# Second attention: the first half of each batch's projected values copied from PSUM by ScalarE instead of VectorE

## The chip, the cores and the metric

One Trainium2 chip, one of its cores. The metric is the device time of one execution in microseconds (us), as the median of several runs. The engines are named as in the profile: PE is TensorE (PEld its weight loads), DVE is VectorE, ACT is ScalarE, POOL is GpSimd, SP is the queue that issues most transfers.

## What is computed

Two layers, each a LayerNorm, a cross attention with a residual, a LayerNorm and a mixture of eight experts with a residual, over 16 batches of 128 tokens of width 128. The change lies in the attention of the second layer. Cut to that:

```python
q = (Q @ wQ_w.T + wQ_b).reshape(N, -1, 16, 64).transpose(0, 2, 1, 3)
k = (K @ wK_w.T + wK_b).reshape(N, -1, 16, 64).transpose(0, 2, 1, 3)
v = (V @ wV_w.T + wV_b).reshape(N, -1, 16, 64).transpose(0, 2, 1, 3)
scores = einsum('bhqd,bhkd->bhqk', q, k) / 8
scores = where(attnMask[:, None], -10000.0, scores)
out = einsum('bhqk,bhkd->bhqd', softmax(scores, axis=-1), v)
x = x + out.transpose(0, 2, 1, 3).reshape(N, -1, 1024) @ wOut_w.T + wOut_b
```

Keys and queries of all batches are projected before this stage. The values `v` of a batch (128 rows, 16 heads x 64 = 1024 columns) are projected inside it, one batch ahead.

## The kernel before

Each engine runs its own written-out list of instructions, in order; semaphores tie the lists together. The stage of the change is `attend_and_mix_layer1`. On every engine it is a loop over slots; slot 4n + q belongs to quarter q (four heads) of batch n. `body(slot)` on each engine writes out what that engine does in a slot, and the order of its lines is the order of execution. Work on one quarter is spread over several slots:

- Slot 4n + q, DVE: `maximum` (L1877): masks the 128x512 scores of the quarter in PSUM (L1882) and takes their row maxima (L1887). The scores come from PE (`scores`, L1603), two quarters at a time, at q = 0 and q = 2.
- One slot later, ACT: `exponentials` (L1783), four ACTIVATEs of 128x128, each with a row sum. DVE: `invert` (L1890), the reciprocals of the sums, which waits for those exponentials. POOL: `probabilities` (L1552), the product of both, 128x512.
- Three slots later, PE: `turn` (L1617), four transposes into the PSUM tile `t_ps`; ACT: `copy_turned` (L1793), their copy to SBUF. Then at odd q PE: `mix` (L1625), probabilities by values into `o_ps`; ACT: `copy_out` (L1799). At q = 0 PE: `project` (L1640) for batch n-2, into the PSUM bank `v_ps`; DVE at q = 1: `residual` and the statistics of the next LayerNorm.

The values of batch n+1 are made in slots q = 2 and q = 3 of batch n. POOL cuts the batch's context columns into a high and a low part at q = 0 (`columns`, L1547, instructions L711 and L713). PE's `values` (L1591) makes one half of 512 columns in three passes (L718 to L720) into the one bank `v_ps`, half 0 at q = 2 and half 1 at q = 3; half 1 waits until half 0 has been copied out (semaphore `valued`), and in PE's list a `turn` stands between the two. DVE's `copy_values` (L1871) copies a half from `v_ps` to the SBUF tile `val`: half 0 at q = 2, behind `maximum` and `invert` of that slot, half 1 at q = 3 in the same place. `copy_values` of half 1 also waits for `mix` of batch n-1, which is the last reader of that part of `val`.

From batch 3 on the routing of the second mixture of experts runs inside the same slots, one segment of two batches at a time (`begins`, L1334, one segment every eight slots). A step of it on DVE comes after the lines above in its slot. In an even batch from 4 on, q = 2 ends with `below_largest` (L1921 to L1930, whose last instruction L1929 writes `r_away`), and q = 3 with `shares`. In an odd batch from 5 on, q = 0 ends with `largest`, q = 1 with `hits`, q = 2 with `gates` (L1959) and q = 3 with `normalise` and `positions`. On ACT a slot begins with `copy_xn` and `gate_exp` (L1816, the exponential of `r_away`) where they are due and ends with `copy_rows` (L1811). POOL scatters the rows of the segment before (L1533), four transfers in four slots.

So in slot q = 2 of a batch n, ACT does `copy_out` of batch n-1, `exponentials` of quarter 1 and `copy_turned` of quarter 3 of batch n-1; in slot q = 3 of an even batch it does `gate_exp` and then `exponentials` of quarter 2. `copy_rows` falls at q = 2 of an even batch, behind `copy_turned`.

After the slots, DVE makes the table of expert tiles, and a loop over 39 tiles follows, whose order and work the change does not touch.

Of the kernel before, what the change touches and what calls it, by code (L numbers as in the profile page):

```python
# [19 lines left out]
ACT = mybir.ActivationFunctionType  # L20
# [3 lines left out]
NB = 16  # L24
# [5 lines left out]
GT = GB * T  # L30
# [1308 lines left out]
def step_of(slot, k):  # L1339

    for s in range(NS):
        if begins(s) + k == slot:
            return s
    return None
# [5 lines left out]
def attend_and_mix_layer1(nc, io, keep, out):  # L1350


    with ExitStack() as ctx:
        def sb(n, shape, dt=F32):
            return ctx.enter_context(nc.sbuf_tensor(n, shape, dt))

        def sem(n):
            return nc.alloc_semaphore(n)
# [7 lines left out]
        val = sb("f_val", [P, 2, HD])  # L1366
# [10 lines left out]
        v_ps = ctx.enter_context(nc.psum_tensor("f_v", [P, GT], F32))  # L1377
        r_ps = ctx.enter_context(nc.psum_tensor("f_r", [P, GT], F32))
        filled = sem("f_filled")
        val_mm, valued = sem("f_val_mm"), sem("f_valued")  # L1380
        scored, masked, maxed, exped = sem("f_scored"), sem("f_masked"), sem("f_maxed"), sem("f_exped")
        inverted, probed, turned, probTed = sem("f_inverted"), sem("f_probed"), sem("f_turned"), sem("f_probTed")
        mixed, outTed, yed, x_done = sem("f_mixed"), sem("f_outTed"), sem("f_yed"), sem("f_x_done")
# [49 lines left out]
        def at_slot(i):  # L1433

            return (i // NQ, i // NQ % 2, i % NQ) if 0 <= i < SLOTS else None

        def slots(s):

            lo = s % 4 * SEG
            return slice(lo, lo + SEG)  # L1440

        def wait_sent(eng, s):

            if s >= 4:
                eng.wait_ge(sent[s % 4], 16 * 2 * SEG * (s // 4))

        with nc.Block() as block:
# [334 lines left out]
            @block.scalar  # L1782
            def _(a):  # L1783
                def exponentials(n, b, q):
                    a.wait_ge(maxed, n * NQ + (q + 1))
                    if n > 0:
                        a.wait_ge(probed, (n - 1) * NQ + (q + 1))
                    for j in range(HQ):
                        ins = a.activation(expd[:, q, j, :], s_ps[:, q, j, :], ACT.Exp,  # L1789
                                           bias=negmax[:, q, j:j + 1], accum_out=total[:, q, j:j + 1])  # L1790
                    ins.then_inc(exped, 1)

                def copy_turned(n, b, q):  # L1793
                    a.wait_ge(turned, n * NQ + (q + 1))
                    if n > 0:
                        a.wait_ge(mixed, 2 * n + (q // 2 - 1))
                    a.activation(probT[:, q, :, :], t_ps[:], ACT.Copy).then_inc(probTed, 1)

                def copy_out(n, half):  # L1799
                    a.wait_ge(mixed, 2 * n + half + 1)  # L1800
                    if n > 0:
                        a.wait_ge(yed, n)
                    a.activation(outT[:, half, :, :], o_ps[:], ACT.Copy).then_inc(outTed, 1)

                def copy_xn(s):
                    a.wait_ge(xn_turned, s + 1)
                    if s:
                        a.wait_ge(logits, s)
                    a.activation(xnT[:], r_ps[:, 0:SEG * T], ACT.Copy).then_inc(xnT_done, 1)

                def copy_rows(s):  # L1811
                    a.wait_ge(xn_done, SEG * s + SEG)
                    wait_sent(a, s)
                    a.activation(xrow[:, 1, slots(s), 0:D], xrow[:, 0, slots(s), 0:D], ACT.Copy).then_inc(xn_copied, 1)

                def gate_exp(s):  # L1816
                    a.wait_ge(away_done, s + 1)
                    a.activation(expg[:, s % 2, :, :], away[:, s % 2, :, :], ACT.Exp).then_inc(expg_done, 1)

                def body(slot):  # L1820
                    n, q = slot // NQ, slot % NQ
                    if step_of(slot, 4) is not None:
                        copy_xn(step_of(slot, 4))
                    if step_of(slot, 6) is not None:
                        gate_exp(step_of(slot, 6))
                    if q == 2 and 1 <= n <= NB:
                        copy_out(n - 1, 0)
                    if q == 0 and 2 <= n <= NB + 1:
                        copy_out(n - 2, 1)
                    if at_slot(slot - 1):  # L1830
                        exponentials(*at_slot(slot - 1))
                    if at_slot(slot - 3):
                        copy_turned(*at_slot(slot - 3))
                    if step_of(slot, 5) is not None:
                        copy_rows(step_of(slot, 5))

                for slot in range(LAST_SLOT):
                    body(slot)

                def copy_xT(i):  # L1840
                    a.wait_ge(x_turned, i + 1)
                    if i >= 2:
                        a.wait_ge(u_done, i - 1)
                    a.activation(xT[:, i % 2, :], x_ps[:, 0:P], ACT.Copy).then_inc(xT_done, 1)

                def copy_inner(i):
                    a.wait_ge(inner_turned, i + 1)
                    if i >= 2:
                        a.wait_ge(downed, i - 1)
                    a.activation(innerT[:, i % 2, :, :], hT_ps[i % 2][:], ACT.Copy).then_inc(innerT_done, 1)  # L1850

                a.wait_ge(yed, NB)
                a.wait_ge(probed, NB * NQ)
                copy_xT(0)
                copy_xT(1)
                for i in range(TILES + 1):
                    if i < TILES:
                        a.wait_ge(g_done, i + 1)
                        if i >= 2:
                            a.wait_ge(innered, i - 1)  # L1860
                        a.activation(relu[:, i % 2, :], g_ps[:, i % 2, :], ACT.Relu).then_inc(relued, 1)
                    if i + 2 < TILES:
                        copy_xT(i + 2)
                    if i >= 1:
                        copy_inner(i - 1)

            @block.vector
            def _(v):
                v.wait_ge(filled, 1)

                def copy_values(n, b, half):  # L1871
                    v.wait_ge(val_mm, 2 * n + half + 1)
                    if n >= 2:
                        v.wait_ge(mixed, 2 * n + half - 3)
                    v.tensor_copy(val[:, b, half * GT:half * GT + GT], v_ps[:]).then_inc(valued, 1)  # L1875

                def maximum(n, b, q):  # L1877
                    if q == 0:
                        batch.wait_loaded(v, n, b)
                    v.wait_ge(scored, n * NQ + (q + 1))  # L1880
                    v.memset(tick[:], 0.0)
                    v.copy_predicated(s_ps[:, q, :, :], mask[:, b, :].unsqueeze(1).broadcast_to([P, HQ, T]),  # L1882
                                      fill[:].unsqueeze(2).broadcast_to([P, HQ, T])).then_inc(masked, 1)
                    v.wait_ge(masked, n * NQ + (q + 1))
                    if n > 0:
                        v.wait_ge(exped, (n - 1) * NQ + (q + 1))
                    v.tensor_reduce(negmax[:, q, :], s_ps[:, q, :, :], AX.X, ALU.max,  # L1887
                                    negate=True).then_inc(maxed, 1)

                def invert(n, b, q):  # L1890
                    v.wait_ge(exped, n * NQ + (q + 1))
                    if n > 0:
                        v.wait_ge(probed, (n - 1) * NQ + (q + 1))
                    v.reciprocal(rtotal[:, q, :], total[:, q, :]).then_inc(inverted, 1)  # L1894

                def residual(n):
                    v.wait_ge(yed, n + 1)
                    v.tensor_tensor(x[:, n, :], x[:, n, :], v_ps[:, 0:D], ALU.add).then_inc(x_done, 1)
# [109 lines left out]
                def body(slot):  # L2008
                    n, q = slot // NQ, slot % NQ
                    if slot < SLOTS:  # L2010
                        maximum(n, n % 2, q)
                    if at_slot(slot - 1):
                        invert(*at_slot(slot - 1))
                    if q >= 2 and n + 1 < NB:
                        copy_values(n + 1, (n + 1) % 2, q - 2)
                    if q == 1 and 2 <= n < NB + 2:
                        residual(n - 2)
                        statistics(n - 2)
                    for k, step_k in ((2, normalise), (5, below_largest), (6, shares), (7, largest), (8, hits),
                                      (9, gates), (10, positions)):  # L2020
                        if step_of(slot, k) is not None:
                            step_k(step_of(slot, k))

                for slot in range(LAST_SLOT):
                    body(slot)
# [126 lines left out]
```

## Time and profile before

| | us |
|---|---|
| median of 3 runs | 803.33 (802.97 to 805.56) |
| the profiled execution | 803.41 |
| its span, first to last instruction | 801.7 |
| second attention with routing, in the span | 440 to 636 |
| end of the routing, table of tiles | 636 to 653 |
| loop over expert tiles, sums, output | 653 to 802 |

A row of the timeline has the start in us, the duration in us, engine, line, operation, what is written from what, and in brackets the idle time of the engine before it with the instruction that ended it. A row of the windows has a stretch, its length and the busy time of each engine in it with the number of instructions. Consecutive instructions of DVE and of ACT overlap at their ends, so the step from one start to the next is a little shorter than the duration.

### The profile page before, as it was taken

What the parts mean: (1) busy time and instruction counts of PE and PEld (TensorE: products, weight loads), DVE (VectorE), ACT (ScalarE), POOL (GpSimd) and SP (SyncE); (2) the same over time, 40 slices, a digit from 0 to 9 for tenths busy, and PEclk for the clock granted to TensorE, in tenths of its full rate; (3) what the DMA queues carried; (4) which work ended last, traced back from release to release, by engine and by line L of the source; (5) the groups of instructions that cost most, each with busy time, mean ns of one, the idle gap of its engine ahead of it and who ended that gap; (6) DMA issues with size and microseconds to landing.
All of it is one profiled execution on the core that took longest, in us unless ns stands there. A gap on an engine that the chain in (4) does not pass through costs nothing. (4 is left out here: it accounts for less than half of the span.)

```text
span 801.7 us, 16198 instructions
## 1 busy us (share of the span) xinstructions
PE 651.6 (81%) x5215; PEld 501.6 (63%) x5215; DVE 571.0 (71%) x1179; ACT 506.1 (63%) x1161; POOL 327.3 (41%) x332
## 2 busy tenths in 40 slices
PE   4367576658999999998799799889889639999990
PEld 2245454436877888886577577777777516677660
DVE  7688999996588787777775678999999633333332
ACT  3677878735877888884455588777878404444440
POOL 4645566684023222200331354665676532332330
PEclk9855868856999999999799899999999959999996
DMA  4695444412469567740400001502210010111105
GB/s 125 145 230 130 81 102 78 92 14 55 104 134 174 127 122 129 139 100 1 143 1 1 6 10 45 193 15 72 57 39 20 18 50 30 41 42 44 39 23 157
DMA packets 121686, 62.63 MB, mean 78 GB/s; under 512 B 66050, under 2 KB 109957, under 8 KB 121488
## 3 DMA queue, kind: packets, MB, share of 16 engines
q1 hardware_dynamic: 117232, 56.44, 30.5%
q0 software_dynamic: 2272, 4.27, 1.5%
q10 hardware_dynamic: 2112, 1.05, 0.4%
q8 instruction: 37, 0.61, 0.3%
q14 instruction: 33, 0.27, 0.1%
HBM read 41.15 MB, written 19.99 MB: 76 GB/s over the span
## 5 line engine op out<-in xcount | busy, mean ns | idle before, releaser
L1017 DVE TENSOR_TENSOR b_in_lo<-b_inner,b_in_hi 128x512 fp32r<-128x512 f32 x128 | 97.6, 795 | 43.3 <-ACT b_in_hi L958 43.2
L970 ACT ACTIVATE b_inner<-b_up,b_b_now 128x512 f32<-128x512 f32 x128 | 87.7, 688 | 33.0 <-PE b_up L720 31.6
L608 POOL TENSOR_TENSOR a_prob<-a_expd,a_rtotal 128x1024 f32<-128x1024 f32 x32 | 75.7, 2365 | 53.5 <-DVE a_rtotal L522 51.4
L1789 ACT ACTIVATE f_expd<-f_s,f_negmax 128x128 f32<-128x128 f32 x256 | 91.0, 381 | 7.0 <-DVE f_negmax L1887 6.7
L2034 DVE TENSOR_TENSOR f_expd<-f_expd,f_s 128x512 f32<-128x512 f32 x39 | 26.8, 688 | 84.9 <-PE f_s L1743 84.9
L958 ACT ACTIVATE b_in_hi<-b_inner 128x512 fp32r<-128x512 f32 x128 | 79.9, 633 | 0.0
L1583 POOL DMA_INDIRECT expert_rows<-f_prob,f_val x39 | 38.3, 982 | 97.3 <-DVE f_prob L2041 97.3
L519 DVE TENSOR_REDUCE a_total<-a_expd 128x64 f32<-128x1024 f32 x32 | 62.6, 1957 | 9.0 <-ACT a_expd L561 9.0
L711 POOL TENSOR_TENSOR b_w_hi<-b_w,b_zeros 128x512 fp32r<-128x512 f32 x14 | 21.2, 1516 | 111.8 <-PE b_down L720 89.1
L576 ACT ACTIVATE kh<-kn 72x2048 bf16<-72x2048 bf16 x16 | 60.6, 3793 | 0.7 <-DMA kn<-k_parts 0.7
L1789 ACT ACTIVATION_READ_ACCUMULATOR f_expd<-f_s,f_negmax 128x1 f32 x256 | 56.5, 221 | 0.0
L718 PE MATMUL b_up<-b_x_hi,b_w_hi 128*128 128x512 f32 x128 | 52.1, 407 | 3.7 <-PEq L391 3.7
L1556 POOL TENSOR_TENSOR w_first<-f_expd,f_rtotal 128x512 f32<-128x512 f32 x32 | 33.2, 1037 | 52.7 <-DVE f_rtotal L1894 52.7
L1759 PEld LDWEIGHTS f_v<-kT,f_probT 128*128 128x128 f32 x312 | 40.8, 191 | 19.7 <-issue 19.7
L471 PE MATMUL a_o<-a_prob,val 128*32 128x64 f32 x1024 | 29.3, 278 | 28.6 <-DMA val<-v_rows 16.7
L1882 DVE COPY_PREDICATED_SCALAR f_s<-f_mask,f_fill 128x512 f32 x64 | 48.0, 749 | 6.1 <-issue 5.3
L561 ACT ACTIVATE a_expd<-a_s 128x1024 f32<-128x1024 f32 x32 | 32.6, 1019 | 30.6 <-PE a_s L457 30.5
L719 PE MATMUL b_up<-b_x_lo,b_w_hi 128*128 128x512 f32 x128 | 51.7, 404 | 0.0
L718 PE MATMUL b_down<-b_in_hi,b_w_hi 128*128 128x512 f32 x128 | 51.0, 398 | 0.8 <-DVE b_in_lo L1017 0.8
L720 PE MATMUL b_up<-b_x_hi,b_w_lo 128*128 128x512 f32 x128 | 51.6, 403 | 0.0
L471 PEld LDWEIGHTS a_o<-a_prob,val 128*32 128x32 f32 x1024 | 22.9, 146 | 45.4 <-issue 24.6
L720 PE MATMUL b_down<-b_in_hi,b_w_lo 128*128 128x512 f32 x128 | 50.9, 397 | 0.0
(254 smaller groups left out, 1771.0 us busy)
## 6 DMA issues: line engine op xcount, KB each, us to landing
b_gate_rows<-gate_rows SPq DMA_DIRECT2D x8, 1024.0 KB, 8.1
sorted_rows<-b_empty SPq DMA_DIRECT2D x11, 726.0 KB, 13.4
kn<-k_parts SPq DMA_DIRECT2D x16, 288.0 KB
qn<-q_parts SPq DMA_DIRECT2D x16, 288.0 KB
b_w<-in_W_dram SPq DMA_DIRECT2D x14, 256.0 KB, 7.7
f_val<-sorted_rows SPq DMA_DIRECT2D x39, 66.0 KB, 1.8
kT<-in_Wg_dram SPq DMA_DIRECT2D x1, 2048.0 KB, 8.1
qT<-in_Wu_dram SPq DMA_DIRECT2D x1, 2048.0 KB, 9.1
```

The source lines that it names most:

```text
L471: ins = t.matmul(o_ps[32 * r:32 * r + 32, b, q, cols], val[:, b, 4 * r + q, :], prob[:, b, 4 * r + q, cols], start=True, stop=True)
L519: v.tensor_reduce(total[:, half, :], expd[:, b, half, :, :].rearrange("p h t -> p t h"), AX.X, ALU.add).then_inc(summed, 1)
L576: a.activation(kh[0:KS, b, :, :, :], kn[:, b, :, :].rearrange("k l (h b) -> k h b l", b=RT), ACT.Copy).then_inc(keyed, 1)
L608: g.tensor_tensor(prob[:, b, :, half * HT:half * HT + HT], expd[:, b, half, :, :], rtotal[:, half, :].unsqueeze(1).broadcast_to([P, H, HT] ...
L718: t.matmul(out, w_hi, x_hi, start=start, stop=False, **kw)
L719: t.matmul(out, w_hi, x_lo, start=False, stop=False, **kw)
L720: return t.matmul(out, w_lo, x_hi, start=False, stop=stop, **kw)
L958: a.activation(in_hi[:, k % 2, c, :], inner[:, k % 2, c, :], ACT.Copy).then_inc(in_hi_done, 1)
L970: a.activation(inner[:, k % 2, c, :], up_ps[:, c, :], ACT.Gelu, bias=b1_now[:, b, c:c + 1]).then_inc(innered, 1)
L1017: v.tensor_tensor(in_lo[:, k % 2, c, :], inner[:, k % 2, c, :], in_hi[:, k % 2, c, :].bitcast(F32), ALU.subtract).then_inc(in_lo_done, 1)
L1789: ins = a.activation(expd[:, q, j, :], s_ps[:, q, j, :], ACT.Exp, bias=negmax[:, q, j:j + 1], accum_out=total[:, q, j:j + 1])
L1882: v.copy_predicated(s_ps[:, q, :, :], mask[:, b, :].unsqueeze(1).broadcast_to([P, HQ, T]), fill[:].unsqueeze(2).broadcast_to([P, HQ, T])). ...
```

## The change

Half 0 of the values of batch n+1 is copied from `v_ps` to `val` by ACT, in slot q = 2 of batch n, between `exponentials` of quarter 1 and `copy_turned`. DVE copies half 1 as before, in slot q = 3. The two halves of batch 0 are still copied by DVE, ahead of the slots. The waits of half 0 move with it: for PE's `values`, and for the last reader of that half of `val`, which `copy_out` in the same ACT slot has already waited for. PE's list is unchanged.

```diff
+                def copy_values(n, b):
+
+                    a.wait_ge(val_mm, 2 * n + 1)
+                    if n >= 2:
+                        a.wait_ge(mixed, 2 * n - 3)
+                    a.activation(val[:, b, 0:GT], v_ps[:], ACT.Copy).then_inc(valued, 1)
...
                     if at_slot(slot - 1):
                         exponentials(*at_slot(slot - 1))
+                    if q == 2 and n + 1 < NB:
+                        copy_values(n + 1, (n + 1) % 2)
                     if at_slot(slot - 3):
                         copy_turned(*at_slot(slot - 3))
...
                     if at_slot(slot - 1):
                         invert(*at_slot(slot - 1))
-                    if q >= 2 and n + 1 < NB:
-                        copy_values(n + 1, (n + 1) % 2, q - 2)
+                    if q == 3 and n + 1 < NB:
+                        copy_values(n + 1, (n + 1) % 2, 1)
```

## Rows read from the trace of the kernel before

**Rows 1.** The page, busy time, share of the span and instructions of each engine
```profile
PE 651.6 (81%) x5215; PEld 501.6 (63%) x5215; DVE 571.0 (71%) x1179; ACT 506.1 (63%) x1161; POOL 327.3 (41%) x332
```

**Rows 2.** The windows: one batch before the routing, two batches with it
```profile
core 0: us, PE busy (x) PEld busy (x) DVE busy (x) ACT busy (x) POOL busy (x), PEclk, DMA share, GB/s
465.31:475.99 10.68, 9.78 (x104) 8.25 (x103) 7.98 (x23) 9.08 (x41) 4.99 (x6) 1.00 0.04 10
...
569.13:592.73 23.60, 20.97 (x221) 17.45 (x220) 21.72 (x68) 18.51 (x80) 15.23 (x19) 1.00 0.23 64
```

**Rows 3.** Two lines of the kernel: the instructions' durations, ns min/median/max, first and last start
```profile
L1875 DVE COPY f_val<-f_v x32: 658/668/692, 441.5 to 615.0; 128x512 f32<-128x512 f32 x32
L1797 ACT ACTIVATE f_probT<-f_t x64: 597/607/657, 452.9 to 630.7; 128x512 f32<-128x512 f32 x64
```

**Rows 4.** The timelines of PE, DVE and ACT in batch 2, around half 0
```profile
470.61 0.39 PE L720 MATMUL f_v<-wv_hi,f_cq_lo 128*128 128x512 f32 x1
...
472.33 0.50 PE L718 MATMUL f_v<-wv_hi,f_cq_hi 128*128 128x512 f32 x1 [0.90 <-DVE f_val L1875]
...
471.62 0.66 DVE L1875 COPY f_val<-f_v 128x512 f32<-128x512 f32 x1
...
471.47 0.60 ACT L1797 ACTIVATE f_probT<-f_t 128x512 f32<-128x512 f32 x1 [0.42 <-PE f_t L1622]
```

**Rows 5.** The timelines of PE and ACT in batch 0
```profile
451.29 0.50 PE L718 MATMUL f_v<-wv_hi,f_cq_hi 128*128 128x512 f32 x1 [3.71 <-DVE f_val L1875]
...
450.60 0.37 ACT L1789 ACTIVATE f_expd<-f_s,f_negmax 128x128 f32<-128x128 f32 x1 [0.25 <-DVE f_negmax L1887]
```

**Rows 6.** The timeline of DVE, batches 10 to 12, the first leg
```profile
567.76 0.18 DVE L1894 RECIPROCAL f_rtotal<-f_total 128x4 f32<-128x4 f32 x1 [0.28 <-ACT f_expd L1789]
...
575.76 0.17 DVE L1894 RECIPROCAL f_rtotal<-f_total 128x4 f32<-128x4 f32 x1
575.84 0.66 DVE L1875 COPY f_val<-f_v 128x512 f32<-128x512 f32 x1
576.42 0.65 DVE L1961 TENSOR_TENSOR r_gsum<-r_top 128x2 f32<-128x2 f32 x1
...
577.72 0.75 DVE L1882 COPY_PREDICATED_SCALAR f_s<-f_mask,f_fill 128x512 f32 x1
...
582.81 0.17 DVE L1894 RECIPROCAL f_rtotal<-f_total 128x4 f32<-128x4 f32 x1
```

**Rows 7.** The timeline of DVE, batch 15, which copies no values
```profile
622.96 0.17 DVE L1894 RECIPROCAL f_rtotal<-f_total 128x4 f32<-128x4 f32 x1
...
624.34 0.75 DVE L1882 COPY_PREDICATED_SCALAR f_s<-f_mask,f_fill 128x512 f32 x1
```

**Rows 8.** The timelines of POOL, PE, DVE and ACT, batch 12, the second leg
```profile
586.35 1.04 POOL L1556 TENSOR_TENSOR f_prob<-f_expd,f_rtotal 128x512 f32<-128x512 f32 x1
...
588.57 1.05 POOL L1556 TENSOR_TENSOR f_prob<-f_expd,f_rtotal 128x512 f32<-128x512 f32 x1
...
587.01 0.39 PE L720 MATMUL f_v<-wv_hi,f_cq_lo 128*128 128x512 f32 x1
...
587.44 0.69 DVE L1875 COPY f_val<-f_v 128x512 f32<-128x512 f32 x1
...
588.45 1.22 DVE L1929 TENSOR_TENSOR r_away<-r_logit,r_gsum 128x16 f32<-128x16 f32 x1
...
591.35 0.18 DVE L1894 RECIPROCAL f_rtotal<-f_total 128x4 f32<-128x4 f32 x1 [0.28 <-ACT f_expd L1789]
...
587.88 0.60 ACT L1797 ACTIVATE f_probT<-f_t 128x512 f32<-128x512 f32 x1 [1.03 <-PE f_t L1622]
588.37 0.41 ACT L1814 ACTIVATE r_xrow<-r_xrow 128x256 f32<-128x256 f32 x1
589.70 0.21 ACT L1818 ACTIVATE r_expg<-r_away 128x16 f32<-128x16 f32 x1 [0.92 <-DVE r_away L1929]
589.83 0.35 ACT L1789 ACTIVATE f_expd<-f_s,f_negmax 128x128 f32<-128x128 f32 x1
```

## The prediction, written before the change was run

> **What bounds the kernel now.** I read the page first. Its busy shares name no single engine: PE 81%, DVE 71%, ACT and POOL less [rows 1]. They are averages over stages, so the next view is the windows of the stage that is changed, and there two regimes stand apart [rows 2]. Before the routing starts, a batch takes 10.68 us, of which PE works 9.78, ACT 9.08 and DVE 7.98. With the routing, two batches take 23.60 us, of which DVE works 21.72, PE 20.97, ACT 18.51 and POOL 15.23. The first regime is close to PE's limit, the second close to DVE's. The granted clock is 1.00 in both, so PE runs at its 2.4 GHz level and no gain or loss of clock is to be expected from a change of tenths of a microsecond.
>
> The timelines then say which wait ends last. In the first regime PE has one pause in a batch: 0.90 us before half 1 of the values, ended by DVE's copy of half 0 [rows 4]; 9.78 + 0.90 is the whole period. PE had finished half 0 at 471.00, but DVE began to copy it only at 471.62, since its list has the maxima and the reciprocals of that slot first. In the second regime DVE runs without a pause from the reciprocals at 567.76 to those at 582.81: I call these 15.05 us the first leg [rows 6]. The second leg goes from 582.81 to the reciprocals at 591.35, 8.54 us: POOL's product, a scatter and the cut of the columns, PE's half 0 (ends 587.40), DVE's copy at 587.44, `below_largest` whose last instruction ends at 589.67, `gate_exp` on ACT at 589.70, four exponentials from 589.83, and the reciprocals, which waited 0.28 us for them [rows 8]. 15.05 + 8.54 is 23.59, the period. Both legs contain one copy of a half 0, and the whole second leg after the copy hangs on it.
>
> **What is removed and added.** Fifteen copies of half 0 leave DVE, one in each of batches 0 to 14, and fifteen appear on ACT. No DMA moves and no queue but DVE's and ACT's changes. The price on DVE is the step from the copy's start to the next start, 576.42 - 575.84 = 0.58 us; the instruction lasts 0.66, so 0.08 of it overlaps its follower [rows 6]. ACT's nearest row is its own copy of 128x512 from PSUM, median 607 ns against DVE's 668 (597 to 657, these are the bounds) [rows 3]; the step from 587.88 to 588.37 is 0.49, so 0.11 of the 0.60 overlaps [rows 8]. That is the value I take, as shape, type, source and function are the same.
>
> The Trainium skill speaks against this direction: its page "ScalarE: Activation LUTs", section "Rules for kernel authors", tells one to put plain element-wise work on VectorE and not on ScalarE. The trace does not agree for this shape, where ACT's copy is the shorter one, 607 against 668 ns. By the page the copies would stay, and the time with them.
>
> **Batches 1 to 4.** ACT stands idle 0.42 us ahead of `copy_turned` at 471.47, so it is free at 471.05, and half 0 is complete at 471.00 [rows 4]. The copy runs from 471.05 to 471.65 and PE, 0.05 us later as after DVE's copy (471.62 + 0.66 = 472.28, next pass at 472.33), goes on at 471.70: 0.63 us earlier. `copy_turned` moves from 471.47 to 471.54, and the exponentials behind it by as much, 0.07 us. Their cover is that POOL's product and the transposes that need them come a quarter or more later; if it were gone, 0.07 x 4 = 0.3 us would be lost. What is late next is PE itself, with 0.27 us of its pause left. DVE's half 1 waits for `mix`, which is on PE and moves with it. 4 x 0.63 = 2.5 us.
>
> **Batch 0.** The same pause is 3.71 us, until 451.29. ACT is free 0.25 before 450.60, at 450.35 [rows 5]; copy and hand-over take 0.65, so PE goes on at 451.00. 0.29 us.
>
> **Batches 5 to 14, five pairs of an odd and an even one.** First leg: the copy at 575.84 goes, 0.58 us. Whether DVE really moves up by that is to be seen in the trace itself, because batch 15 has no values to copy: from its reciprocals at 622.96 to the next mask at 624.34 it takes 1.38 us [rows 7], where batch 11 takes 577.72 - 575.76 = 1.96 [rows 6]. The difference is 0.58. ACT's added copy falls here into a pause that is as long as the one below, and PE's half 1 starts earlier.
>
> Second leg, in the old times up to the end of half 0 at 587.40. ACT has been idle 1.03 us before 587.88, so it is free at 586.85 and starts the copy at 587.44, as DVE did [rows 8]. Behind it stand `copy_turned` (587.93 in place of 587.88), `copy_rows` (0.49 later, 588.42), `gate_exp` and the exponentials. `copy_rows` lasts 0.41, less the overlap of 0.11 is 0.30: `gate_exp` at 588.72 if its input is there. `below_largest` no longer has the copy ahead of it; from the copy to its last instruction there are 588.45 - 587.44 = 1.01 us, of which the copy is 0.69 - 0.08 = 0.61. So `r_away` begins at 587.84 at the latest and meets none of POOL's products, the one from 586.35 having ended at 587.39 and the next beginning at 588.57. It is ready before 588.72. The exponentials follow `gate_exp` by 0.13, at 588.85, and the reciprocals them by 591.35 - 589.83 = 1.52, at 590.37. That is 0.98 us earlier than 591.35. The list of ACT is then what is late next.
>
> A pair gains 0.58 + 0.98 = 1.56, and the period falls to about 22.0, still above PE's 20.97 and above ACT's 18.51 + 2 x 0.49 = 19.5 [rows 2]. Five pairs: 7.8 us. The least they give, if the copies return only their own steps, is 5 x (0.58 + 0.61) = 5.95.
>
> Behind batch 15 come the last steps of the routing and the loop over expert tiles, which depend on what lies before them and move up whole. The sum is 0.3 + 2.5 + 7.8 = 10.6. The profiled execution took 803.41 us, 801.7 of it span; the median of the runs is 803.33, practically the same. 803.4 - 10.6 = 792.8 us.
>
> **Rivals.** First, the copies give back only their own steps, because the freed ACT list or POOL's chain takes up the rest: 0.3 + 2.5 + 5.95 = 8.8, 794.7 us. For it speaks that `copy_turned`, `copy_rows` and `gate_exp` stand in one line behind the new copy; against it, that ACT's pauses of 0.42 and 1.03 us lie just there [rows 4, 8].
>
> Second, `r_away` stays late. It lasts 1.22 us now, for 16 columns, and ends 0.05 after the product that POOL began at 588.57 [rows 8]: DVE waits that product out. Should it again start after the beginning of a product, `gate_exp` comes as late as now, the second leg keeps its 8.54 us, and a pair gains 0.58: 0.3 + 2.5 + 2.9 = 5.7, 797.7 us. It would have to start 0.73 us later than 587.84 for that. The rule behind it is in the Trainium skill, "SBUF — State Buffer", section "Who interferes with whom": a VectorE instruction with two SBUF inputs and a GpSimd instruction that reads SBUF exclude each other, and the second to start waits for all of the first; by that rule the trace agrees, 1.22 against POOL's 1.05.
>
> Third, the side of a loss: ACT's list becomes the bound. The copy waits at the head of ACT's list for PE's half 0, and behind it stand the copy of the transposes, whose PSUM tile PE needs next, and the exponentials that DVE's reciprocals wait for. If ACT had no pause there, each of 15 batches would be longer by its step, 0.49 us, and DVE's freed time would pass in waiting: 15 x 0.49 = 7.3, 810.7 us. It decides from the point where ACT's pause falls below 0.49 and its exponentials arrive last. The first regime, with 0.42, is just past the first of these conditions but not the second; the 0.28 us at 591.35 says that the second holds in even batches, where the pause is 1.03.
>
> Fourth, nothing: the waits rearrange and give the steps back within each pair, 803 us. Against it speaks that both regimes have the copy inside the period's chain.
>
> **How the numbers follow.** Forecast 0.58; first rival 0.17; second 0.10; still faster than 790.6 (the second leg shrinking by more than ACT's list allows here) 0.03; nothing 0.07; loss 0.05. The range goes from 790.6, which is the forecast with 0.4 us a pair more, to 797.8, which takes in the first two rivals. Faster or slower by over 0.3%, or 2.4 us, is about what a measurement of this kernel can tell from no change: faster 0.88, same 0.07, slower 0.05.
>
> **What would show it.** In the changed profile the 15 ACT rows of the copy should last about 0.6 us; the window of a batch before the routing should shrink to about 10.05 us, with PE's pause before half 1 at 0.2 to 0.3 us; that of a pair to about 22.0 us; `r_away` in even batches should last 0.2 to 0.5 us; DVE should show a new wait of about 0.5 us or more for the exponentials in even batches. The prediction is wrong if the pair stays above 23 us, if ACT's copy lasts clearly longer than 0.66 us, or if `copy_turned` is late by more than a tenth and PE's transposes wait for it.

## The result, and the profile after

The changed kernel took 793.6 us (median of 4 runs) against 803.15 us of the kernel before on the same chip: a ratio of 0.989, 95% interval 0.986 to 0.993. A second comparison of the same two kernels, below, gave 793.0 against 802.9, 0.988 (0.985 to 0.991). The forecast was 792.8, between 790.6 and 797.8. The profiled execution took 794.73 us, 793.0 of it span.

The page of the changed kernel; 15 instructions have left DVE and 15 have come to ACT, beside [rows 1]:

```profile
PE 648.8 (82%) x5215; PEld 500.0 (63%) x5215; DVE 560.2 (71%) x1164; ACT 513.3 (65%) x1176; POOL 327.4 (41%) x332
```

The windows, one batch before the routing and two with it, answer to [rows 2]:

```profile
core 0: us, PE busy (x) PEld busy (x) DVE busy (x) ACT busy (x) POOL busy (x), PEclk, DMA share, GB/s
472.40:482.43 10.03, 9.78 (x104) 8.26 (x103) 7.92 (x22) 9.43 (x42) 5.91 (x8) 1.00 0.04 10
561.74:583.99 22.25, 20.85 (x221) 17.34 (x220) 19.58 (x66) 19.61 (x83) 15.27 (x19) 1.00 0.19 55
```

The early batch has fallen from 10.68 to 10.03 us, PE working 9.78 in both. The pair has fallen from 23.60 to 22.25; DVE works 19.58 in place of 21.72, so it now stands idle 2.67 us of a pair, where it stood 1.88 before.

Where the early batch's gain lies is one row of PE, [rows 4] beside it (PE, then ACT, batch 3):

```profile
478.77 0.50 PE L718 MATMUL f_v<-wv_hi,f_cq_hi 128*128 128x512 f32 x1 [0.25 <-ACT f_val L1810]
...
478.12 0.60 ACT L1810 ACTIVATE f_val<-f_v 128x512 f32<-128x512 f32 x1
478.61 0.59 ACT L1797 ACTIVATE f_probT<-f_t 128x512 f32<-128x512 f32 x1
```

PE's pause ahead of half 1 is 0.25 us where it was 0.90. ACT's copy lasts 0.60 and its step is 0.49. The copies of all batches, by tile (durations are ns min/median/max):

```profile
L1810 ACT ACTIVATE f_val<-f_v x15: 597/597/645, 447.2 to 601.7; 128x512 f32<-128x512 f32 x15
...
L1884 DVE COPY f_val<-f_v x17: 658/691/693, 439.9 to 604.9; 128x512 f32<-128x512 f32 x17
```

The second leg of a pair, [rows 8] beside it (POOL, PE, ACT and DVE, batch 12):

```profile
576.29 1.09 POOL L1533 DMA_INDIRECT sorted_rows<-r_xrow,r_where  x1 [0.17 <-issue]
577.42 0.47 POOL L711 TENSOR_TENSOR f_cq_hi<-f_cq,f_zeros 128x128 fp32r<-128x128 f32 x1
...
578.37 1.04 POOL L1556 TENSOR_TENSOR f_prob<-f_expd,f_rtotal 128x512 f32<-128x512 f32 x1
579.57 1.01 POOL L1533 DMA_INDIRECT sorted_rows<-r_xrow,r_where  x1 [0.15 <-issue]
...
578.47 0.50 PE L718 MATMUL f_v<-wv_hi,f_cq_hi 128*128 128x512 f32 x1 [1.15 <-POOL f_cq_lo L713]
...
579.47 0.60 ACT L1810 ACTIVATE f_val<-f_v 128x512 f32<-128x512 f32 x1 [0.64 <-PE f_v L720]
579.96 0.59 ACT L1797 ACTIVATE f_probT<-f_t 128x512 f32<-128x512 f32 x1
580.44 0.42 ACT L1821 ACTIVATE r_xrow<-r_xrow 128x256 f32<-128x256 f32 x1
580.75 0.22 ACT L1825 ACTIVATE r_expg<-r_away 128x16 f32<-128x16 f32 x1
580.85 0.37 ACT L1789 ACTIVATE f_expd<-f_s,f_negmax 128x128 f32<-128x128 f32 x1
...
579.35 0.17 DVE L1938 TENSOR_TENSOR r_away<-r_logit,r_gsum 128x16 f32<-128x16 f32 x1
...
582.40 0.18 DVE L1903 RECIPROCAL f_rtotal<-f_total 128x4 f32<-128x4 f32 x1 [1.48 <-ACT f_expd L1789]
```

ACT runs without a gap from the copy through `copy_turned`, `copy_rows` and `gate_exp` to the exponentials. `r_away` lasts 0.17 us instead of 1.22 and is long done when `gate_exp` needs it: it starts just before a product of POOL ends (579.41) and ends 0.05 us before POOL's next scatter starts. DVE waits 1.48 us for ACT, where it waited 0.28.

### The profile page after: what moved, and what is told of

Read it like the earlier page. It is cut to its first block and busy times, and to the rows that moved or that the text cites. A ratio compares the mean times of both kernels' runs of the same rounds, so it can differ in the third digit from the quotient of the medians.

```text
span 793.0 us, 16198 instructions
## 1 busy us (share of the span) xinstructions
PE 648.8 (82%) x5215; PEld 500.0 (63%) x5215; DVE 560.2 (71%) x1164; ACT 513.3 (65%) x1176; POOL 327.4 (41%) x332
## 5 line engine op out<-in xcount | busy, mean ns | idle before, releaser
L1017 DVE TENSOR_TENSOR b_in_lo<-b_inner,b_in_hi 128x512 fp32r<-128x512 f32 x128 | 99.5, 810 | 40.7 <-ACT b_in_hi L958 40.5
L719 PE MATMUL b_down<-b_in_lo,b_w_hi 128*128 128x512 f32 x128 | 50.7, 396 | 0.0
```

Of the source, the lines that this page charges most:

```text
L719: t.matmul(out, w_hi, x_lo, start=False, stop=False, **kw)
L1017: v.tensor_tensor(in_lo[:, k % 2, c, :], inner[:, k % 2, c, :], in_hi[:, k % 2, c, :].bitcast(F32), ALU.subtract).then_inc(in_lo_done, 1)
```

## The experiments

Medians are of runs beside the kernel before on the same chip (802.6 to 802.9 us in three comparisons); intervals are of the ratio to it. "Early" is the length of batch 2, from the first mask of a batch to that of the next (rows of DVE's timeline), "odd" and "even" are the two batches of a steady pair.

| kernel | us | ratio, 95% | early | odd + even = pair |
|---|---|---|---|---|
| before, two profiles | 802.9 | 1 | 10.68, 10.67 | 12.29 + 11.31 = 23.60 |
| changed, again | 793.0 | 0.985 to 0.991 | 10.02 | 11.70 + 10.55 = 22.25 |
| early batches alone | 800.0 | 0.994 to 0.999 | 10.02 | 12.27 + 11.31 = 23.58 |
| routed batches alone | 796.1 | 0.990 to 0.995 | 10.68 | 11.70 + 10.55 = 22.25 |
| second ACT copy | 796.1 | 0.990 to 0.995 | 10.34 | 11.70 + 10.85 = 22.55 |
| copy behind the transposes | 800.7 | 0.996 to 0.999 | 10.94 | 11.90 + 11.36 = 23.26 |
| the same, `r_away` from PSUM | 801.3 | 0.997 to 1.000 | 10.94 | 11.88 + 11.35 = 23.23 |
| both halves on ACT | 795.2 | 0.989 to 0.993 | 10.46 | 11.75 + 10.55 = 22.30 |
| scatters one slot later | 793.4 | 0.986 to 0.990 | 10.01 | 12.30 + 10.08 = 22.38 |
| that, and `copy_rows` later | 793.0 | 0.986 to 0.990 | 10.02 | 12.30 + 10.08 = 22.38 |
| scatters at 11, 12, 13, 15 | 794.0 | 0.986 to 0.991 | 10.02 | 12.48 + 9.96 = 22.44 |
| that, `r_away` from PSUM | 789.4 | 0.980 to 0.985 | 10.02 | 12.49 + 9.69 = 22.18 |

**The changed kernel and the one before, once more.** The edit is none.

> The changed kernel once more, unedited, for a second profile of it. In the first one PE ran at a low granted clock for some 3 us in each of three places (near 453, 511 and 614 us), and batches 1 and 6 and the tail behind batch 15 were longer there than the rest of the trace lets one expect, by about 3 us in sum. If these stretches belong to the kernel (its pauses of PE), they stand in the same batches again, and the time is 793.6 us within 1. If they come by chance, they stand elsewhere or are missing, and the span is up to 3 us shorter, about 790. The pairs of routed batches should take 22.25 us again.

> The kernel before once more, for a second profile of it. In its first profile no routed batch had a stretch of low granted clock, while each of five profiles of kernels with the copy on ACT, in part or whole, had one of about 3 us in one routed batch, which was longer by about 1.1 us. If the stretch comes by chance where PE has paused, and has nothing to do with the copy, this profile may show one too. If it comes only with PE's new pauses, all routed pairs of this profile take 23.60 us at a clock of 1.00.

The steady batches came out alike to 0.01 us. Of the three stretches of low clock the one at the start of batch 1 was half as long (3.4 us for 6.8) and mostly ahead of it, the one in batch 6 was gone, and the one in batch 15 stood there again. Batch 1 took 9.60 us instead of 11.29, batch 6 10.71 instead of 11.77, but now batch 10 took 11.63 instead of 10.55, so the span was 794.2 us and not about 790. The windows of PE show how one comes. In the first profile, batch 6 (the first three lines), then the same place in batch 8:

```profile
508.46:509.96 1.50, 0.87 (x16) 0.68 (x14) 1.38 (x6) 1.50 (x7) 1.47 (x2) 1.00 1.04 390
509.96:511.46 1.50, 0.82 (x3) 0.67 (x4) 1.37 (x6) 0.89 (x6) 1.42 (x3) 0.83 0.61 235
511.46:512.96 1.50, 1.50 (x7) 1.06 (x6) 1.47 (x4) 0.63 (x2) 1.31 (x3) 0.50 0.04 15
...
531.93:533.43 1.50, 0.88 (x16) 0.69 (x14) 1.37 (x6) 1.50 (x7) 1.41 (x2) 1.00 0.00 0
533.43:534.93 1.50, 0.97 (x5) 0.78 (x6) 1.37 (x6) 0.89 (x6) 1.45 (x2) 1.00 0.14 45
534.93:536.43 1.50, 1.25 (x9) 0.83 (x7) 1.45 (x4) 1.46 (x5) 1.34 (x2) 1.00 0.00 0
```

And the second profile, batch 10:

```profile
554.43:555.93 1.50, 0.87 (x16) 0.68 (x14) 1.38 (x6) 1.50 (x7) 1.41 (x2) 1.00 0.00 0
555.93:557.43 1.50, 0.97 (x3) 0.71 (x4) 1.36 (x6) 0.90 (x6) 1.45 (x2) 0.84 0.13 45
557.43:558.93 1.50, 1.50 (x6) 1.15 (x5) 1.45 (x4) 0.92 (x2) 1.34 (x2) 0.50 0.01 5
```

PE had stood still for nearly half of 3 us, and then its clock fell from the 2.4 GHz level (1.00) to the 1.2 GHz level (0.50) for some 3 us; batch 8 has almost the same pause and kept 1.00. So the stretch follows a pause of PE that every pair has, and in which of them the clock falls changes from one execution to the next. In the second profile of before all routed pairs take 23.58 to 23.60 us at a clock of 1.00, as in the first, but batch 15 of it has such a stretch:

```profile
621.70:623.20 1.50, 1.50 (x14) 1.17 (x15) 1.42 (x4) 1.07 (x5) 0.10 (x1) 0.50 0.00 0
```

Of the twelve profiles of kernels with the copy on ACT, in part or whole, five had one of batches 5 to 14 that was longer by about 1 us in this way. One of the five is batch 5 of the kernel with the early batches alone, where DVE copies half 0 as before. So the copy on ACT is not needed for such a stretch; whether it makes one more likely in the pairs, two profiles of before are too few to say.

**The two regimes apart.**

```diff
-                    if q == 2 and n + 1 < NB:
+                    if q == 2 and n <= 4:
                         copy_values(n + 1, (n + 1) % 2)
...
-                    if q == 3 and n + 1 < NB:
-                        copy_values(n + 1, (n + 1) % 2, 1)
+                    if (q == 3 or q == 2 and n > 4) and n + 1 < NB:
+                        copy_values(n + 1, (n + 1) % 2, q - 2)
```

The other kernel has the conditions the other way round, ACT from n = 5 on and DVE at n < 5.

> ACT copies half 0 only for the values made in batches 0 to 4; in the routed batches DVE keeps both halves. If each regime gives its own share, the early batches take 10.02 us as in the changed kernel, the routed pairs 23.60 us as before, and the time is 803.2 less 0.3 and 4 x 0.66, about 800.3 us. If the early batches only move a wait that the routed ones have to pay again, nothing is left: 803 us.

> The other half of the change alone: ACT copies half 0 only for the values made in batches 5 to 14. If each regime gives its own share, the early batches take 10.68 us as before and the routed pairs 22.25 us, five times 1.35 us less: 803.2 - 6.75, about 796.5 us. If the low clock near batch 6 is brought by the early batches' new order, it is missing here and the time is about 795.5 us. The two halves together should make 9.5 us, what the whole change gave.

800.0 and 796.1 us: 2.9 and 6.8 us less than before, 9.7 in sum, where the whole change gave 9.9 beside the same runs of before. In each the other regime stayed where it was, at 23.58 and at 10.68. Within the intervals, of some 2 us each, the regimes give their shares independently.

**ACT's cost doubled.**

```diff
                     a.activation(val[:, b, 0:GT], v_ps[:], ACT.Copy).then_inc(valued, 1)
+                    a.activation(spare[:].rearrange("p (m d) -> p m d", d=D), wo[:, 0:GT // D, :], ACT.Copy)
```

> The changed kernel with a second ACT copy of 128x512 behind the first one, from a constant tile to a spare one that nobody reads: about 0.5 us more on ACT's list in each of 15 batches, with nothing else changed. If ACT's list is what is late next in the even routed batches, as the prediction says, a pair grows by 0.5 us, from 22.25 to 22.75 (2.5 us in five). Batches 1 to 4 then have ACT busy for 9.08 + 0.5 + 0.5 = 10.1 of 10.02 us and grow by 0.1 to 0.5 us each. In sum 796.5 to 798 us. If ACT had slack everywhere, 793.6 us. If ACT's list were the bound in every batch, 15 x 0.49 more, 801 us.

796.1 us. Batch 2 grew by 0.32 us and the pair by 0.30, less than the 0.5 expected of the pair. The windows of batch 3 and of a pair:

```profile
474.14:484.50 10.36, 9.97 (x104) 8.18 (x103) 7.91 (x22) 9.90 (x43) 5.91 (x8) 1.00 0.04 10
564.39:586.94 22.55, 21.01 (x221) 17.23 (x220) 19.39 (x65) 20.45 (x84) 15.26 (x19) 1.00 0.17 51
```

Batches 1 to 3 grew by 0.40, 0.32 and 0.33 (batch 1 starts at the low clock in both), batch 4 not at all (11.33 for 11.34), the five pairs by 0.30 each: about 2.5 us, of the 3.1 by which the medians differ. Of the added step of 0.52 some 0.3 comes through in batches 2 and 3 and once per pair, in the even batch alone. So ACT's list is on the path there after the change, with some 0.2 us to spare; batch 4 and the odd batches have more than 0.5 to spare.

**Both halves on ACT.**

```diff
-                    if q == 2 and n + 1 < NB:
-                        copy_values(n + 1, (n + 1) % 2)
+                    if q >= 2 and n + 1 < NB:
+                        copy_values(n + 1, (n + 1) % 2, q - 2)
```

ACT's function takes the half as an argument, and DVE's copy at q = 3 goes.

> ACT copies half 1 too, at q = 3 behind its exponentials; DVE copies no values in the slots. DVE's list in a routed pair loses two more steps of 0.61 us and the 0.17 us that it waits for the mix of the batch before. If DVE's list is the bound, a pair gains up to 1.4 us, and the time is 787 us. But this copy waits on ACT for that mix, which PE makes behind half 1 and the transposes, and behind it in ACT's list stands the copy of the transposes: if ACT's list is the bound once its pauses are gone (the prediction's case of a loss), each of the early batches grows by 0.5 us or more and the pairs gain nothing: 796 us or above.

795.2 us. Batches 2 and 3 grew by 0.44 and 0.43, batch 4 by 0.34, batch 1 by 0.07; with 0.05 in each pair that makes 1.5 us, of the 2.2 by which the medians differ, within their intervals. The pair stayed at 22.30. Two copies of 0.66 to 0.69 us a pair left DVE, but its busy time fell only from 19.58 to 19.44: `r_kept`, the last step of `shares`, lasts 1.08 us where it lasted 0.29, ending with a product of POOL, and `normalise` 1.29 where it lasted 0.96. The window of batches 11 and 12, then `r_kept` and the product in batch 12 (DVE, POOL):

```profile
562.85:585.15 22.30, 20.91 (x219) 17.36 (x220) 19.44 (x63) 20.39 (x84) 15.30 (x19) 1.00 0.20 57
...
584.03 1.08 DVE L1946 TENSOR_TENSOR r_kept<-r_expg,r_grec 128x16 f32<-128x16 f32 x1
...
584.02 1.05 POOL L1556 TENSOR_TENSOR w_first<-f_expd,f_rtotal 128x512 f32<-128x512 f32 x1
```

So in the pairs this run did not relieve DVE, and it does not show which list binds there. The row of ACT that shows the price in the early batches is the wait for `mix`, batch 3:

```profile
482.99 0.60 ACT L1810 ACTIVATE f_val<-f_v 128x512 f32<-128x512 f32 x1 [0.70 <-PE f_o L1635]
```

This is the prediction's case of a loss, in the early batches, where ACT had the least room, at 0.34 to 0.44 us a batch and not 0.49.

**The place in ACT's list.**

```diff
-                    if q == 2 and n + 1 < NB:
-                        copy_values(n + 1, (n + 1) % 2)
                     if at_slot(slot - 3):
                         copy_turned(*at_slot(slot - 3))
+                    if q == 2 and n + 1 < NB:
+                        copy_values(n + 1, (n + 1) % 2)
```

> ACT copies half 0 behind the copy of the transposes of the same slot and not ahead of it; DVE is relieved as before. PE makes those transposes after half 0, so the copy starts some 0.9 us later. If the place in ACT's list matters as the prediction worked it out for the early batches, PE's pause ahead of half 1 grows from 0.25 to about 1.2 us there and batches 1 to 4 take about 11.0 us in place of 10.02: 4 us more. In the routed batches nothing waits for PE's half 1, and the pairs stay at 22.25 us: about 797.5 us. If the gain is only DVE's relief, and the place is open, 793.5 us.

800.7 us: of 9.9 us the change keeps 2.1 when two lines of ACT's list change places. The early batches took 10.94, as worked out. But the pair took 23.26 where 22.25 was expected, and the expectation that nothing waits for PE's half 1 there is wrong. `r_away` was again caught behind POOL's product (1.58 us, batch 12), which could have been the reason; the next run takes that away, with `below_largest` reading the logits where PE left them:

```diff
-                    v.tensor_copy(logit[:, b, :, :], r_ps[:, 0:SEG * E].rearrange("p (n e) -> p n e", e=E)
-                                  ).then_inc(logit_read, 1)
-                    v.wait_ge(logit_read, s + 1)
-                    then(v.tensor_reduce(gsum[:], logit[:, b, :, :], AX.X, ALU.max))
-                    v.tensor_tensor(away[:, b, :, :], logit[:, b, :, :], gsum[:].unsqueeze(2).broadcast_to(each),
+                    raw = r_ps[:, 0:SEG * E].rearrange("p (n e) -> p n e", e=E)
+                    then(v.tensor_reduce(gsum[:], raw, AX.X, ALU.max))
+                    v.tensor_tensor(away[:, b, :, :], raw, gsum[:].unsqueeze(2).broadcast_to(each),
                                     ALU.subtract).then_inc(away_done, 1)
```

PE's `rank` then waits for `away_done` in place of `logit_read`.

> ACT's copy behind the copy of the transposes, as in the run on the place, which took 800.7 us, and the subtraction reads PSUM and one SBUF input. In that run the early batches took 10.94 us as worked out, but the pairs 23.22 and not 22.25, with the subtraction at 1.58 us (median). If the collision with POOL's product is the whole of that, the pairs fall back to about 22.2 us and the time to 800.7 - 5 = 795.7 us. If the later copy itself holds the pair, it stays above 23 us and the time at 800 us.

801.3 us, pair 23.23: the collision was gone and the pair did not move. First `r_away` and the reciprocals of the run with the copy at the later place, with POOL's scatter and product beside them, then PE and DVE of the run with `r_away` from PSUM, both in batch 12:

```profile
584.58 1.58 DVE L1938 TENSOR_TENSOR r_away<-r_logit,r_gsum 128x16 f32<-128x16 f32 x1
...
587.84 0.18 DVE L1903 RECIPROCAL f_rtotal<-f_total 128x4 f32<-128x4 f32 x1 [0.28 <-ACT f_expd L1789]
...
584.03 1.01 POOL L1533 DMA_INDIRECT sorted_rows<-r_xrow,r_where  x1 [0.15 <-issue]
585.07 1.05 POOL L1556 TENSOR_TENSOR f_prob<-f_expd,f_rtotal 128x512 f32<-128x512 f32 x1
```

```profile
587.46 0.50 PE L718 MATMUL f_v<-wv_hi,f_cq_hi 128*128 128x512 f32 x1 [1.18 <-ACT f_val L1810]
...
586.34 0.17 DVE L1936 TENSOR_TENSOR r_away<-f_r,r_gsum 128x16 f32<-128x16 f32 x1
...
589.24 0.18 DVE L1903 RECIPROCAL f_rtotal<-f_total 128x4 f32<-128x4 f32 x1 [1.33 <-ACT f_expd L1789]
589.99 0.69 DVE L1884 COPY f_val<-f_v 128x512 f32<-128x512 f32 x1 [0.58 <-PE f_o L1635]
```

The late copy makes PE pause 1.18 us before half 1; `mix` stands behind half 1 on PE, and DVE's copy of half 1 waits 0.58 for it. Reciprocals that come earlier only lengthen that wait: the copy starts 0.75 us behind them here, 0.20 in the run where `r_away` is late. So PE's half 1 is on a path of the routed pair too, of which the prediction's two legs know nothing.

**What holds the pair now.** In the even batch POOL's scatter stands ahead of the columns (the first two rows of the second leg above), and PE waits 1.15 us for them.

```diff
-                        if step_of(slot, 10 + part) is not None:
-                            scatter(step_of(slot, 10 + part), part)
+                        if step_of(slot, 11 + part) is not None:
+                            scatter(step_of(slot, 11 + part), part)
```

> The changed kernel with POOL's four scatters of a segment one slot later. In an even routed batch the first of them (1.1 us) stood ahead of the cut of the context columns, for which PE's half 0 waits, and behind half 0 hang the copy, the gate's exponential and the exponentials for which DVE waits 1.48 us. If this chain bounds the even batches, half 0 comes up to 1.1 us earlier and a pair falls from 22.25 to about 21.2 us, not below PE's work of 20.97: about 5 us less, 788.5 us. If DVE's own list binds just behind, only part of it comes, 791 us. In odd batches the last scatter now stands ahead of the columns; if that is late, the gain is paid back there, 793 us.

In the next kernel `copy_rows` is moved from step 5 to step 6 as well:

> As the run with the later scatters, and ACT's copy of the rows (its step was worked out as 0.30 us) one slot later too, so that it stands behind the exponentials and not ahead of the gate's. If ACT's list from the copy of half 0 to the exponentials is what DVE waits for, this gives up to 0.3 us more per pair, 1.5 us in sum: 787 us. If PE is the bound by then, nothing: the same as the run with the later scatters.

793.4 and 793.0 us, no gain. The even batch fell to 10.08, the odd one rose to 12.30. PE waited 0.60 us in the odd batch for the columns behind the last scatter, and DVE's `r_both` and `r_away` ended with products of POOL (0.95 and 1.12 us). In the second kernel PE's wait is 0.29 us and the odd batch as long, so this wait alone does not set its length. The rows of the first, batches 11 and 12 (PE, then DVE):

```profile
567.25 0.50 PE L718 MATMUL f_v<-wv_hi,f_cq_hi 128*128 128x512 f32 x1 [0.60 <-POOL f_cq_lo L713]
...
567.27 0.95 DVE L1965 TENSOR_TENSOR r_both<-r_hit 128x16 bf16<-128x16 f32 x1
...
580.51 1.12 DVE L1938 TENSOR_TENSOR r_away<-r_logit,r_gsum 128x16 f32<-128x16 f32 x1
```

The next kernel has the scatters at the steps `(11, 12, 13, 15)[part]`, and the last one that with `r_away` from PSUM as above.

> The changed kernel with the four scatters at steps 11, 12, 13 and 15 in place of 10 to 13, so that neither the columns of an even batch nor those of an odd one stand behind a scatter. With all four one step later, even batches fell from 10.55 to 10.08 us and odd ones rose from 11.70 to 12.30, where PE waited 0.60 us for the columns behind the last scatter. If that wait was what the odd batch paid, it falls back to 11.70, a pair takes 21.78 us in place of 22.25, and the time is some 2.4 us below the changed kernel's, about 790.7 us. If the odd batch is bound by something else, a pair stays at 22.4 us: 793.5 us.

> As the run with the scatters at 11, 12, 13 and 15, and the routing's two first steps on DVE read the logits where PE left them in PSUM; the copy of the logits to SBUF (a step of 0.18 us) is left out, and the subtraction has one SBUF input and not two. With the scatters one step later that subtraction took 1.12 us (median) in place of 0.17, ending with POOL's product. If it is the two SBUF inputs that make it wait for POOL, it takes about 0.2 us here beside the product, the even batch falls by up to 1 us, and a pair comes to PE's work of 20.97 us or a little above: 787 to 788 us. If any DVE instruction waits there, it stays at 1.1 us and the time at that of the run it is compared with, less 0.2 a pair.

794.0 us: PE's wait in the odd batch was gone, but the odd batch rose again, to 12.48. This time another small instruction of DVE ended with POOL's product, in all odd batches from 7 on. Batch 5, in which POOL has no scatter yet and the instruction lasted 0.17 us, took 11.70. Batch 11 (DVE, then POOL):

```profile
568.75 1.47 DVE L1971 TENSOR_SCALAR r_gsum<-r_gsum 128x2 f32<-128x2 f32 x1
...
568.02 1.09 POOL L1533 DMA_INDIRECT sorted_rows<-r_xrow,r_where  x1 [0.19 <-issue]
569.15 1.05 POOL L1556 TENSOR_TENSOR f_prob<-f_expd,f_rtotal 128x512 f32<-128x512 f32 x1
```

With `r_away` reading PSUM it lasted 0.17 us in all eight segments, and the even batch fell to 9.69. The kernel took 789.4 us (0.980 to 0.985), the best of all; its interval lies below that of the run that differs in the reading of the logits alone (0.986 to 0.991) and touches that of the changed kernel (0.985 to 0.991). Its steady pair of 22.18 is only 0.07 us below 22.25, so 787 to 788 was not reached. Against the changed kernel's second profile batch 4 is 0.40 us shorter (10.93 for 11.33), batches 5 and 6 are 1.01 shorter, 7 and 8 0.29 longer, and the three pairs behind them 0.07 shorter each: 1.3 of the 3.6 us. Where the rest lies was not found. Beside that run, batches 1 to 14 of the two profiles differ by 1.7 us and the medians by 4.6; the profiled execution, 791.9 us, is the slowest of the kernel's five.

## Why the prediction was right, step by step

**Batches 1 to 4.** 0.63 each was forecast, with a pause of 0.27 left; the trace has a pause of 0.25, and batches 1 to 3 are shorter by 0.71 (second profile), 0.66 and 0.65. Batch 4 gave only 0.19: there `r_away` of the first segment lasted 0.85 us where it had lasted 0.25. The second rival holds in that one batch: with `r_away` from PSUM, at 0.17 us, batch 4 takes 10.93 where it takes 11.33. **Batch 0.** PE's pause fell from 3.71 to 3.32, 0.39 for 0.29.

**The second leg.** Forecast 7.56 us from reciprocals to reciprocals; 574.84 to 582.40 is 7.56. The order of events was as worked out too: ACT without a gap, `r_away` early, DVE waiting for the exponentials, 1.48 us where half a microsecond or more was said. The rule of the Trainium skill behind the second rival ("SBUF — State Buffer", section "Who interferes with whom") also says that a VectorE instruction with at most one SBUF input, outside the fast two-port modes, does not contend. The trace agrees: with one input in PSUM `r_away` started 0.12 us before a product (578.64 and 578.76, batch 12, the last kernel of the table) and lasted 0.17; with both in SBUF, in the kernel before, it started 0.12 us before one and lasted 1.22.

That `r_away` escaped was by a narrow margin, and in part luck. The prediction has it start at 587.84 at the latest, which lies inside a scatter of POOL:

```profile
587.54 1.01 POOL L1533 DMA_INDIRECT sorted_rows<-r_xrow,r_where  x1 [0.15 <-issue]
```

Its condition for the second rival, a start behind the beginning of a product (588.57), is not what the rows show: `r_away` started 0.12 us ahead of the product in the kernel before, 0.49 ahead with the copy at the later place, both times while a scatter ran, and ended with the product. A start at the bound would have been such a one. In the changed kernel it came 0.52 us earlier against the copy than the bound, and was done 0.05 us before the scatter. No run frees `r_away` in the kernel before, so how much of the 0.98 us that escape gives, and how much the moved copy, stays open; with the copy at the later place the escape alone gave nothing.

**The first leg** was mis-sized. Forecast 14.47 us; 560.16 to 574.84 is 14.68. DVE's copy of half 1 starts 0.26 us after the reciprocals where a step of 0.09 is usual:

```profile
560.16 0.18 DVE L1903 RECIPROCAL f_rtotal<-f_total 128x4 f32<-128x4 f32 x1 [1.50 <-ACT f_expd L1789]
560.42 0.69 DVE L1884 COPY f_val<-f_v 128x512 f32<-128x512 f32 x1
```

It waits for `mix`, and that costs 0.17 of the 0.21 us. In the run with the copy at the later place and `r_away` from PSUM, where the wait stands in the row (0.58), the copy starts 0.12 us behind the end of `mix`; here, in batch 10, `mix` ends at 560.30, 0.12 before 560.42:

```profile
559.21 1.09 PE L1635 MATMUL f_o<-f_probT,f_val 128*64 128x128 f32 x16
```

The prediction had this wait in view for the early batches and said that it moves with PE; for the pairs it said only that PE's half 1 starts earlier, and put the wait at nothing. The trace of the kernel before would have priced it (PE, batch 12):

```profile
588.19 0.50 PE L718 MATMUL f_v<-wv_hi,f_cq_hi 128*128 128x512 f32 x1 [0.35 <-DVE f_val L1875]
...
589.52 1.09 PE L1635 MATMUL f_o<-f_probT,f_val 128*64 128x128 f32 x16
```

`mix` ended at 590.61 there and the copy started at 591.45, 0.72 us later than it had to. The reciprocals came 0.98 us earlier, PE's half 1 only 0.10, its pause going from 0.35 to 0.25: 0.72 + 0.10 - 0.98 is -0.16. So a pair gained 1.35 us and not 1.56, and five pairs 6.75 and not 7.8; the run with the routed batches alone gave 6.8.

**The clock.** "No gain or loss of clock" holds for the windows read, but not for every execution of the pairs. From the first mask of batch 1 to that of batch 15 the two profiles of before have 161.3 us, those of the changed kernel 155.15 and 153.46. Less the long batches (1.69 and 1.06 in the first, 1.08 in the second, each against the same batch of the other profile) both are 152.4: 8.9 us for batches 1 to 14, against 10.3 forecast. With batch 0 that is 9.3; the medians gave 9.6 and 9.9, and their intervals take in 9.3. What the low clock costs in the median stays open.

**The rivals.** The first one's 1.19 us a pair was a little closer to the measured 1.35 than the 1.56: a part of the second leg's gain was indeed taken up, not by ACT or POOL but by PE's `mix`, at the start of the next first leg. The third, the loss, did not come with one half, and the doubled copy shows how close it was: 0.2 us of room in batches 2 and 3 and in a steady even batch. The copy's own price was right, 597 ns (median) for 607 and a step of 0.49. The row of the Trainium skill that the prediction sets against it ("ScalarE: Activation LUTs", section "Rules for kernel authors") names relu, max, min, add and mul and gives its factor for bf16; a copy of f32 from PSUM is not among them, so 607 against 668 ns does not contradict it. The range's lower end, 790.6, is the forecast with 0.44 us a pair more, not 0.4.

## What to carry to other kernels

Moving work to a less busy engine paid here by where the step stands in that engine's list, not by the engine's share of the span: the same copy one step lower kept 2.1 of 9.9 us. When a leg between two waits is shortened, price every wait inside the other leg again, for the engine that arrives earlier can meet one that cost nothing before. After the first move look which list is next: here a second copy moved the same way gained nothing and lengthened batches 2 to 4 by 0.34 to 0.44 us. And when work leaves an engine, compare its busy time, not only its instructions: there two copies left DVE and 0.14 us of its busy time.

## What the runs showed of the hardware

The small DVE instructions of the routing last 0.13 to 0.3 us where nothing holds them, and 0.65 to 1.6 us in the rows shown where they end with a product of POOL. They need not start behind the product: `r_away` at 584.58 and the sum of gates at 568.75, above, started while a scatter of POOL ran, before the product, and ended with the product behind it. When POOL's work or DVE's was moved, the wait went to another instruction: `r_away` (1.22 before, 1.58 with the copy lower), `r_both` 0.95, `r_kept` 1.08, the sum of gates 1.47. The last has one SBUF input, so two inputs are not the only form that waits; the Trainium skill, "SBUF — State Buffer", section "Who interferes with whom", names `tensor_scalar` among the operations that can, in their fast two-port modes; no run here shows which mode it took. Reading one operand from PSUM ended the wait for the subtraction.

PE's clock fell from 1.00 to 0.50 after a pause that other batches of the same execution passed without a fall. One such stretch goes with a batch longer by about 1 us (1.06 and 1.08 between the two profiles of the changed kernel), most of what the change gave in one pair, so a batch for a comparison is chosen by its granted clock.
